# A graph network on one core: five slots of loaded tiles and unpacked pieces, four tiles of marks, in place of four and eight

## The edit

The ring has 5 slots (4 before) of 8 KB per partition, and the marks 4 tiles (8 before) of 2 KB per partition, so the sum is the same. The partial sums that are brought back in the second pass lie in the marks' memory and have 4 slots (8 before). As a tile of marks is overwritten after four tiles and not eight, each mark waits as well until the pack of the group that it overwrites is done. The general program keeps four slots (`G_RING`, `g_slot`). With `RING` the second pass also unpacks four pieces ahead of its step where it unpacked three.

```diff
-RING = 4
+RING = 5
+G_RING = 4
...
-MARK_RING = 8
+MARK_RING = 4
...
-PART_SLOTS = 8
+PART_SLOTS = 4
...
             load_tile(3)
+            load_tile(4)
             for g in range(RING, NC * TC):
                 sp.wait_ge(marked, g - RING + 1)
                 sp.wait_ge(counted, g - RING + 1)
                 load_tile(g)
...
                 if g >= MARK_RING:
                     dve.wait_ge(tile_mm, g - MARK_RING + 1)
+                    dve.wait_ge(pack4_ready, (g - MARK_RING) // GT + 1)
```

More of the change, by code:

```diff
@@ L152, in __init__ @@
         self.x_in = [sem(f"g_x_in{q}") for q in range(4)]
-        self.tile_in = [sem(f"g_tile_in{s}") for s in range(RING)]
+        self.tile_in = [sem(f"g_tile_in{s}") for s in range(G_RING)]
         self.tile_mm, self.tile_red, self.degstep = sem("g_tile_mm"), sem("g_tile_red"), sem("g_degstep")
@@ L294, in slot, with g_slot @@
             return ring[:, (i % RING) * TILE:(i % RING + 1) * TILE]
+        def g_slot(i):
+            return slot(i % G_RING)
         def mark_tile(g):
@@ L383, in body @@
                                 g = c * TC + i + NC * TC * p
[L384 to L389, removed]
+                                if not (p == 0 and first and par == 0 and i < G_RING):
+                                    sp.wait_ge(G.tile_mm, g - G_RING + 1)
+                                    if p == 0 or (p == 1 and first and par == 0 and i < G_RING):
+                                        sp.wait_ge(G.tile_red, g - G_RING + 1)
+                                sp.dma_start(g_slot(i), adj_t[bass.ds(c * TC + i, 1), :, :].rearrange("o p n -> p (o n)")
+                                             ).then_inc(G.tile_in[i % G_RING], 16)
                     chunks(sp, body)
@@ L579, in body @@
                             for i in range(TC):
-                                pe.wait_ge(G.tile_in[i % RING], 16 * (t * (TC // RING) + i // RING + 1))
+                                pe.wait_ge(G.tile_in[i % G_RING], 16 * (t * (TC // G_RING) + i // G_RING + 1))
                                 if p == 0 and first and par == 0 and i % 4 == 0:
@@ L586, in body @@
                                     j = i * TB + q
-                                    last = nc.tensor.matmul(acc_ps[par][:, :], h[:, j * D:(j + 1) * D], slot(i)[:, q * CW:(q + 1) * CW],
+                                    last = nc.tensor.matmul(acc_ps[par][:, :], h[:, j * D:(j + 1) * D], g_slot(i)[:, q * CW:(q + 1) * CW],
                                                             start=(j == 0), stop=(j == NB - 1 and p < 2))
@@ L1094, in body @@
                                     g = c * TC + i
-                                    dve.wait_ge(G.tile_in[i % RING], 16 * (c * (TC // RING) + i // RING + 1))
+                                    dve.wait_ge(G.tile_in[i % G_RING], 16 * (c * (TC // G_RING) + i // G_RING + 1))
                                     if i == 0 and not first:
                                         dve.wait_ge(G.dcol_done, c - 1)
-                                    til = slot(i).rearrange("p (q n) -> p n q", q=TB)
+                                    til = g_slot(i).rearrange("p (q n) -> p n q", q=TB)
                                     nc.vector.tensor_reduce(acc if i == 0 else degtile, til, AX.X, ALU.add).then_inc(G.tile_red, 1)
```

## The computation

```python
# layer 0
h = relu(layernorm(x))
x1 = swish((adj @ h) @ W0 + b0)
x2 = swish((adj @ x1) @ W0 + b0)
x = x + x2
# layer 1
h = relu(layernorm(x))
a_hat = adj + eye
d = sum(a_hat, axis=1) ** -0.5
x = x + ((a_hat * d[:, None] * d[None, :]) @ h) @ W1.T + b1
```

## The kernel as it stood

| | |
|---|---|
| time, median of 3 | 1496.16 us (1495.65 to 1497.3) |
| profiled execution | 1496.04 us, span 1494.2 us |
| TensorE busy | 1397.5 us (94%) |
| VectorE busy | 965.4 us (65%) |
| ScalarE busy | 628.2 us (42%) |
| HBM read | 284.69 MB |
| granted TensorE clock, mean | 0.983 |

### One profiled run, no edit

The page is one execution under the profiler, slowest core; times in us unless marked ns, Lnnn a source line. Parts: engine busy times, 40 slices in busy tenths (PEclk is TensorE's granted clock), DMA queues, the critical chain, the costliest instruction groups (busy, mean ns, idle before and its releaser), DMA issues.

```text
span 1494.2 us, 18073 instructions
## 1 busy us (share of the span) xinstructions
PE 1397.5 (94%) x6598; PEld 652.0 (44%) x6598; DVE 965.4 (65%) x2271; ACT 628.2 (42%) x751; POOL 40.7 (3%) x30
## 2 busy tenths in 40 slices
PE   1677999999999999999999998888999999999998
PEld 0233444444444444444444444444444444444444
DVE  5889999999888886786774677566523333233331
ACT  4888887788777676666560122121000000000000
POOL 0100000000000000000000111110000000000000
PEclk9789999999999999999999999999999999999999
DMA  8789999999999898787760111110000000000000
GB/s 293 272 337 399 407 405 407 396 405 412 397 382 370 332 355 352 296 356 281 299 252 29 36 57 57 50 64 29 29 22 22 15 22 22 14 15 29 15 15 23
DMA packets 77165, 297.72 MB, mean 199 GB/s; under 512 B 5648, under 2 KB 38928, under 8 KB 44304
## 3 DMA queue, kind: packets, MB, share of 16 engines
q1 hardware_dynamic: 58304, 284.71, 49.1%
q10 hardware_dynamic: 18768, 11.80, 2.4%
HBM read 284.69 MB, written 11.80 MB: 198 GB/s over the span
## 4 chain that ended last, share of the span: by engine, by line
PE 75%; DVE 12%; DMA 8%; ACT 3%; issue 2%; SPq 0%; POOL 0%; DVEq 0%; ACTq 0%
PE acc_ps L540 19%; PE acc_ps L541 19%; PE acc_ps L481 9%; PE acc_ps L482 9%; DMA ring<-adj 8%; PE early_ps L454 5%; PE early_ps L453 5%; PE z_ps L436 3%; DVE marks L778 2%; PE kept_ps L462 2%; PE kept_ps L463 2%; ACT unused L649 2%; DVE ring L305 1%; DVE count_a L813 1%; ACT node_b L610 1%
## 5 line engine op out<-in xcount | busy, mean ns | idle before, releaser
L649 ACT ACTIVATE unused<-ring 128x2048 uint8<-128x2048 uint32 x256 | 488.6, 1909 | 119.4 <-DMA ring<-adj 108.2
L481 PE MATMUL acc_ps<-marks,node_a 128*128 128x512 fp8e4 x1024 | 396.0, 387 | 68.8 <-DVE node_a L771 48.3
L482 PE MATMUL acc_ps<-marks,node_a 128*128 128x512 fp8e4 x1024 | 395.8, 386 | 1.8 <-issue 1.8
L540 PE MATMUL acc_ps<-ring,node_a 128*128 128x512 fp8e4 x1024 | 388.1, 379 | 2.1 <-DVE ring L305 1.9
L541 PE MATMUL acc_ps<-ring,node_a 128*128 128x512 fp8e4 x1024 | 388.1, 379 | 0.0
L778 DVE TENSOR_SCALAR marks<-ring 128x2048 uint8<-128x2048 f32 x256 | 314.7, 1229 | 73.9 <-DMA ring<-adj 46.2
L305 DVE TENSOR_SCALAR ring<-bits 128x256 uint32<-128x256 uint32 (+1 forms) x784 | 158.3, 280 | 153.8 <-PE acc_ps L541 153.6
L481 PEld LDWEIGHTS acc_ps<-marks,node_a 128*128 128x128 f16 x1024 | 101.6, 99 | 207.6 <-issue 95.4
L690 ACT ACTIVATE nT<-acc_ps 128x512 f32<-128x512 f32 x16 | 9.6, 597 | 425.6 <-PE acc_ps L541 425.6
L540 PE MATMUL acc_ps<-ring,node_b 128*128 128x512 fp8e4 x416 | 160.1, 385 | 16.7 <-DVE ring L305 16.7
L541 PE MATMUL acc_ps<-ring,node_b 128*128 128x512 fp8e5 x416 | 160.1, 385 | 0.0
(11 more groups left out here) (111 smaller groups left out, 993.6 us busy)
## 6 DMA issues: line engine op xcount, KB each, us to landing
ring<-adj SPq DMA_DIRECT2D x256, 1024.0 KB, 7.5
xch<-x SPq DMA_DIRECT2D x16, 256.0 KB, 2.9
xn_scratch<-xnew ACTq DMA_DIRECT2D x16, 256.0 KB, 2.3
xch<-xn_scratch SPq DMA_DIRECT2D x16, 256.0 KB, 2.8
out<-xnew ACTq DMA_DIRECT2D x16, 256.0 KB, 2.3
part_scratch<-stage ACTq DMA_DIRECT2D x13, 256.0 KB, 5.4
marks<-part_scratch SPq DMA_DIRECT2D x13, 256.0 KB, 3.1
b_sb<-b SPq DMA_DIRECT2D x2, 64.0 KB, 7.2
```

The source lines that it names most:

```text
L481: nc.tensor.matmul(acc_ps[c % 2][:, :], hi_of(node_a16, j), byte, start=(j == 0), stop=False)
L482: last = nc.tensor.matmul(acc_ps[c % 2][:, :], lo_of(node_a16, j), byte, start=False, stop=(j == NB - 1))
L540: nc.tensor.matmul(into[:, :], hi_of(node, j), byte.bitcast(E4), start=opens, stop=False)
L649: nc.scalar.activation(unused[:, :], slot(g).bitcast(U32), ACT.Sign, accum_out=nz_count[:, g:g + 1]).then_inc(counted, 1)
```

## On the chip

Run time went down by 1.4%.

The kernel takes 1475.49 us (median of 4 runs, 1474.96 to 1475.74) against 1496.32 us before (median of 4; the table above has the first three, 1496.16): 20.8 us less, ratio 0.986 with a 95% interval of 0.9843 to 0.9877. In the profiled execution (1475.38 us, span 1473.5 us) TensorE is busy for 1389.7 us and VectorE for 968.0 us; the mean granted clock is 0.988 (0.983 before).

A forecast was written before the change was run, and what follows sets the result against it. Transfers were taken to bound the first pass up to about 300 us, TensorE the rest. 1496.2 us, plus 4 for the first pass, minus 13 for the later passes, gave 1487 us, range 1477 to 1500.

The forecast's parts named there:

- gives one arrival back: First pass: the fifth loaded slot returns one tile arrival; a tile lands every 2.6 us.
- charged 4 us: First pass: net cost of 4 us from fewer tiles of marks, waits on the pack and the fifth loaded slot.
- the limit of four tiles: First pass, chunks 4 to 6: TensorE lags 4 to 7 us, VectorE may lead by four tiles, 10 us of arrivals.
- The pack that each group of marks must now wait for: First pass: each mark opening a group waits for the pack's end, a short bubble 64 times.
- the rival: First pass, chunks 3 to 8: blocked VectorE holds back transfers; 20 us lost against 13 won gives 1503 us; slower 0.22.
- 13 us off: Second and third passes: one more piece slot removes 13 of TensorE's 18.6 us of waiting for unpacked pieces.
- nearly as loaded: Second and third passes: VectorE is almost as loaded as TensorE, so only 13 of 18.6 us are taken off.

## Looking back

### Why the prediction was wrong in its size and right in its direction

**The main cause.** The kernel became 20.8 us faster through two separate slots. With the fifth slot for unpacked pieces, and four for loaded tiles, it took 1484.4 us (ratio 0.9917); with the fifth slot for loaded tiles, and four for pieces, 1486.4 us (0.9935); with only the ring of marks cut from eight tiles to four (and the partial sums' slots with it), 1495.5 us (0.9999, 0.999 to 1.0009). The first two multiply to 0.9853, and the whole change measured 0.986 (0.9843 to 0.9877).

**The step that failed: the fifth loaded slot "gives one arrival back".** The prediction held that the transfers bound the first pass up to about 300 us, so that one more slot would save one arrival, 2.6 us, and it charged 4 us for the pass as a whole, which leaves some 6.6 us for the smaller ring of marks and its wait on the pack. The slot gave 9.6 us by the times ((0.9999 - 0.9935) x 1496) and 9.4 us by the traces, and the smaller ring cost nothing measurable. The transfers did set the pace there, but their rate of 403 to 410 GB/s was no ceiling: it was set by the four slots. With the marks alone cut, and four loaded slots, it was 401 GB/s between 220 and 320 us; with the fifth loaded slot back, and four for pieces, 420 GB/s. Between 220 and 320 us the kernel before loads 403 GB/s, so, as an estimate, four tiles of 1.05 MB go round in 4.19 MB / 403 GB/s = 10.4 us, of which 7.8 us is the median landing and the remaining 2.6 us is the time until VectorE has marked and ScalarE has counted the tile. Windows before and after (busy TensorE, its weight loads, VectorE, ScalarE, GpSimd, clock, DMA share, GB/s):

```profile
220.00:320.00 100.00, 96.06 (x464) 44.44 (x462) 92.91 (x121) 79.87 (x86) 0.00 (x0) 1.00 1.00 403
```

```profile
220.00:320.00 100.00, 98.30 (x479) 46.33 (x478) 96.24 (x125) 84.61 (x90) 0.00 (x0) 1.00 1.01 421
```

With five slots the rate is 421 GB/s, 4.5% more for 25% more tiles outstanding. By the same estimate the round trip grows from 10.4 to 12.5 us, and 1.5 of these 2.1 us are the landing, which stretches from 7.8 to 9.3 us. I read that as the transfers nearing a limit of their own, which isn't shown: six slots weren't tried. The DMA share says 1.00 and 1.01 in the two cases and doesn't tell them apart. The Trainium skill, Perfetto Trace Analysis, section Identifying the Most-Contended Engine, says that the busy share of 16 DMA engines misleads and that the HBM utilisation is to be used; this pair of rows agrees. The Trainium skill, HBM Reference, section Specifications (TRN2), has about 425 GB/s for a core that streams alone. The 421 GB/s after are close to it; by that figure, as an estimate, the 403 before left some 5% free.

**Where in the first pass the fifth slot pays.** All of it is won before 320 us. From 320 to 780 us TensorE is busy without a break in every one of these kernels and does 2199 or 2200 matmuls, so what it has done by 320 us sets when the first pass ends. A matmul passes every 0.209 us there, and 44 matmuls more are 9.2 us:

| kernel | matmuls by 320 us | first pass ends, us |
|---|---|---|
| four loaded slots, five for pieces | 1096 | 802.1 |
| before the change | 1107 | 799.7 |
| only the marks cut | 1112 | 798.8 |
| five loaded slots from tile 48 on | 1117 | 797.7 |
| five loaded slots for the first 48 tiles | 1128 | 795.3 |
| five loaded slots from tile 16 on | 1142 | 792.1 |
| five loaded slots, four for pieces | 1151 | 790.4 |
| the whole change | 1151 | 790.3 |

By the times, allowing five outstanding tiles only from tile 16 on lost nothing that can be measured (ratio 0.9862); only from tile 48 on, it gave 0.9902; only up to tile 48, 0.9887. With none it was 0.9917. So the first 16 tiles give nothing that can be measured, tiles 16 to 48 about 4.5 to 6.3 us ((0.9917 - 0.9887) and (0.9902 - 0.9860) x 1496), the tiles from 48 on about 2.2 to 4.0 us ((0.9917 - 0.9902) and (0.9887 - 0.9860) x 1496). The intervals are as wide as these steps, and the first three rows of the table load in the same way and differ by 3.3 us, so the split is rough. That tiles 16 to 48 are worth more each fits with where TensorE lacked work before: it was busy for 61.2 of the 80 us from 60 to 140 us, and for 169.5 of the 180 us from 140 to 320 us. No run tests that. An idea of mine that the whole lead is won while VectorE normalises at 37 to 49 us fell: with four outstanding tiles in that stretch the kernel took 1476.3 us.

**The marks: the charge was wrong, the reasoning on the limit partly right.** I had written that the limit of four tiles would be touched rather than hit in chunks 4 to 6, that from chunk 7 on TensorE is the bound, and had charged for it. With the marks alone cut, VectorE waits for TensorE for 57.8 us in the first pass (4.0 us before), and all of it lies after 320 us, when 105 of the 256 tiles are marked, which is about where chunk 7 begins. Before that, where the transfers set the pace, VectorE never waits for TensorE. After it VectorE waits, but TensorE doesn't, and the time of the pass is TensorE's, as forecast. Over the whole pass TensorE waited for marks for 18.5 us instead of 17.0, and the pass ended at 798.8 us instead of 799.7. The pack that each group of marks must now wait for cost nothing measurable either, and the rival, which had VectorE's waiting hold back the transfers for 20 us, didn't come about.

**The second and third pass: nearly the right size.** I had taken 13 us off for TensorE's 18.6 us of waiting on unpacked pieces. The two passes became 9.6 and 1.7 us shorter, 11.3 us together. The waiting for pieces vanished entirely, but the projections now wait 10.6 us for VectorE's sums (1.4 us before). I had kept 5.6 us back because VectorE is "nearly as loaded" as TensorE there. The rows don't say that: in the second pass VectorE was busy for 145.1 of 228.6 us and TensorE for 210.4. What holds TensorE up is the order of VectorE's work. In one step of the kernel after it gates and normalises a chunk from 887.6 to 894.8 us, then unpacks for 4.4 us, and only then writes the sums. With the added slot for pieces and four for loaded tiles the 10.6 us were there too. With four slots of pieces the 18.6 us for pieces were back to the tenth, although the pass started at 790.4 us.

The sum by what was measured: 1496.3 - 9.4 (first pass) - 11.3 (second and third) = 1475.6 us, against 1475.49. The first pass was forecast 13.4 us too long, the other two 1.7 us too short.

### What to carry to other kernels

Here a stream at 403 GB/s, with its queue busy all the time, still rose to 421 GB/s with one more tile outstanding. So try one more before you take a rate for the limit. Slots x bytes / rate is the round trip of a slot, and its parts (landing, then the time until the slot is free) tell whether another slot went into a higher rate or into longer landings. When a buffer between two engines is cut, look at the reader's wait and at when it falls, not at the new wait of the writer: 57.8 us of waiting cost nothing here, as the reader had work all that time. When a slot removes one wait, expect part of it back at the next thing that the same engine delivers: 18.6 us of waiting for pieces left 10.6 us of waiting for sums. And a gain need not show as less waiting: of the 9.4 us of the first pass only 2.9 were idle time of TensorE (70.6 us before, 67.7 after).

### What the runs showed of the hardware that wasn't expected

- 403 GB/s and 421 GB/s both show as a DMA share of 1.00 to 1.01, with median landings of 7.8 and 9.3 us for tiles of 1 MB. The share alone reads as a full queue; the rate had 4.5% left.
- TensorE's busy time fell from 1397.5 to 1389.7 us with the same 6598 matmuls. 6.5 of the 7.8 us lie in the first pass (729.1 to 722.6 us for 3396 records in each). A matmul's record is 379 ns long where one passes every 0.209 us, so, as an estimate, a gap of less than 0.17 us between two matmuls counts as busy.
- The mean granted clock rose from 0.983 to 0.988. The clock carries little of the gain: executions of the kernel before at 0.988 took 1494.86 and 1495.21 us, those of the kernel after, all at 0.988, 1474.96 to 1475.74. Between 45 and 50 us, where TensorE runs nothing, the clock stands at 0.50 (the 1.2 GHz level) before and 0.53 after, and from 50 to 55 us at 0.50 in both.
- The spread of one kernel's executions differs: 1477.45 to 1484.5 us with five slots from tile 48 on, 1474.96 to 1475.74 with the whole change, four executions each. No run shows why.
